# Feed-forward weights cast to bf16 scratch memory during the first stage of a transformer layer on 8 cores

## The chip, the cores and the metric

The program runs on one Trainium2 chip, on all 8 cores at once. Each core gets one sequence of 2048 rows of 1024 f32 numbers and all the weights, and computes its own output; the cores exchange nothing, though they share the chip's memory. The time is device microseconds (us) of the slowest core.

## The reference

One layer with two parts, both with a residual sum:

```
x = x + attention(layernorm(x))     # 16 heads of 64, row i sees rows i-128 to i
x = x + ffn(layernorm(x))
attention: g = x Wg' + bg, v = x Wv' + bv; g against itself gives the scores,
           scaled by a "fitness" per row and by its sum over all 2048 rows, softmax, times v, times Wo', + bo
ffn:       h = relu(x W_fc')^2 (1024 -> 4096), y = h W_proj' (4096 -> 1024),
           output = number of spikes in 5 steps of a threshold recursion on y, over 5
```

All weights arrive as f32 in device memory. W_fc and W_proj are 16 MB each.

## The kernel before

The program is written out by hand, one instruction list per engine, tied together by semaphores. T = 2048 rows are 16 tiles t of 128 rows; NC = 8 is the number of 128-wide blocks of 1024, and NF = 32 that of 4096.

**First stage** (0 to about 197 us in the profile). For each tile SP (SyncE's DMA queue) loads 512 KB of x into one of the two buffers `xa` (L297), VectorE takes its statistics (L641) and normalizes it (L650), TensorE transposes it (L412) and multiplies it by Wg (L444) and, three tiles later, by Wv (L429). SP issues the load of tile t when tile t-2 has been normalized; VectorE reads it first in its statistics, in the loop turn after next. GpSimd (POOL) issues the loads of Wg, Wv and Wo at the start (L365, L373) and then has one multiplication per tile (`gh`, L380), which waits for VectorE's `inv_sb` (L682).

**Attention stage** (about 197 to 392 us). A loop over steps d, two for each tile of 128 rows and one after another with all engines in lockstep: TensorE does the scores (L502 to L508), the sums and the weighting by v (L526 to L535) and the product with Wo (L598, L601); ScalarE does the exponentials (L893); VectorE masks them (L726), divides (L759) and adds the residual `x` = product + `xr` (L748). `xr` is x again, loaded by SP two tiles ahead into one of two buffers (L303), behind the store of the finished tile (L330, 512 KB) on the same queue. In two of every four tiles VectorE also scales the keys (L717). Finished tiles are normalized and stored (`xtd`, L336). A late or slow `xr` stops L748, and behind it on VectorE L759, and so TensorE. During this stage POOL issues the weight loads of the feed-forward part as SBUF space comes free: `wfcA` (L384) when the first stage's last product is done, `wfcB` (L394, L397) and `wpA` (L388) after the 12th and the 20th weighting, `wpB` after the 28th, `wpC` and `wpD` after the last product with Wo. Each load reads f32 and writes bf16: the DMA engines cast on the way. All POOL loads are on one queue (q0), all loads and stores of SP on another (q1), and both run on the same 16 DMA engines. POOL's queue:

```
gp.wait_ge(s_V, NT)
for k in range(4):
    gp.dma_start(out=wfcA[:, 4096 * k:4096 * (k + 1)],
                 in_=wfcT[128 * k:128 * (k + 1), :]).then_inc(s_wfc, 16)
```

**Feed-forward stage** (about 392 us to the end). Four blocks of 512 rows, each 256 products for the first matrix (L552) and 256 for the second (L576), TensorE without a gap; ScalarE's relu (L899), VectorE's square (L733) and the spikes (L803, L808) lie beside it, and after the last block behind it.

Of the kernel before, what the change touches and what calls it, by code (L numbers as in the profile page):

```python
# [7 lines left out]
BF16 = mybir.dt.bfloat16  # L8
# [4 lines left out]
T, D, H, HD, FF = 2048, 1024, 16, 64, 4096  # L13
NT = T // 128
NC = D // 128
# [35 lines left out]
def build_core():  # L51
    nc = bass.Bass("TRN2", target_bir_lowering=False)
# [5 lines left out]
    wfcT = nc.dram_tensor("wfcT", [D, FF], F32, kind="ExternalInput")  # L58
    wprojT = nc.dram_tensor("wprojT", [FF, D], F32, kind="ExternalInput")
# [7 lines left out]
    constsI = nc.dram_tensor("constsI", [128, 4], F32, kind="ExternalInput")  # L67
    out = nc.dram_tensor("out", [T, D], F32, kind="ExternalOutput")
    x2d = nc.dram_tensor("x2d", [T, D], F32)
    xtd = nc.dram_tensor("xtd", [NT, 128, D], BF16)  # L70

    es = contextlib.ExitStack()

    def sem(name):
        return es.enter_context(nc.semaphore("sem_" + name))
# [5 lines left out]
    def at(name, off, n, dt):  # L81
        return nc.alloc_sbuf_tensor_at(name, [128, n], dt, offset=base + off)
# [37 lines left out]
    wfcB = at("wfcB", o, 4 * 4096, BF16)  # L120
# [56 lines left out]
    s_cst, s_bg, s_bo = sem("cst"), sem("bg"), sem("bo")  # L177
    s_wg = [sem("wg0"), sem("wg1")]
    s_wv = [sem("wv0"), sem("wv1")]
    s_wo, s_wfc = sem("wo"), sem("wfc")  # L180
    s_wp = [sem(f"wp{i}") for i in range(4)]
    s_x = [sem("x0"), sem("x1")]
    s_bn, s_mv, s_lv, s_rs, s_xn = sem("bn"), sem("mv"), sem("lv"), sem("rs"), sem("xn")
# [47 lines left out]
    def by_head(tensor, off, row):  # L231
        return bass.AP(tensor, off, [[row, 128], [1, H], [0, HD]])

    def heads(ap):
        return ap.rearrange("p (h d) -> p h d", h=H)
# [127 lines left out]
    def gpsimd_program(gp):  # L363
        def load_cols(dst, src, nh, s):
            gp.dma_start(out=dst[:].rearrange("p (c d) -> p c d", c=NC)[:, :, 512 * nh:512 * nh + 512],  # L365
                         in_=src[:].rearrange("(c p) d -> p c d", p=128)[:, :, 512 * nh:512 * nh + 512]
                         ).then_inc(s, 16)

        for nh in range(2):
            load_cols(wg_sb, wgT, nh, s_wg[nh])  # L370
        for nh in range(2):
            load_cols(wv_sb, wvT, nh, s_wv[nh])
        gp.dma_start(out=wo_sb[:].rearrange("p (c d) -> p c d", c=NC),  # L373
                     in_=woT[:].rearrange("(c p) d -> p c d", p=128)).then_inc(s_wo, 16)
        for t in range(NT):
            gp.wait_ge(s_inv, t + 1)
            gp.wait_ge(s_gh, t + 1)
            if t >= 2:
                gp.wait_ge(s_trh, n_ht["g2", t - 2] + 1)
            gp.tensor_tensor(heads(gh2[t % 2][:]), heads(ghat[t % 3][:]),  # L380
                             by_head(inv_sb, H * t, 256), ALU.mult).then_inc(s_g2, 1)
        gp.wait_ge(s_V, NT)
        for k in range(4):
            gp.dma_start(out=wfcA[:, 4096 * k:4096 * (k + 1)],  # L384
                         in_=wfcT[128 * k:128 * (k + 1), :]).then_inc(s_wfc, 16)

        def load_wproj(dst, f0, f1, s):
            gp.dma_start(out=dst[:].rearrange("p (j d) -> p j d", d=1024),  # L388
                         in_=wprojT[128 * f0:128 * f1, :].rearrange("(j p) d -> p j d", p=128)
                         ).then_inc(s, 16)  # L390

        gp.wait_ge(s_PV, 12)
        for k in range(4, 7):
            gp.dma_start(out=wfcB[:, 4096 * (k - 4):4096 * (k - 3)],  # L394
                         in_=wfcT[128 * k:128 * (k + 1), :]).then_inc(s_wfc, 16)
        gp.wait_ge(s_PV, 20)
        gp.dma_start(out=wfcB[:, 4096 * 3:4096 * 4], in_=wfcT[128 * 7:128 * 8, :]  # L397
                     ).then_inc(s_wfc, 16)
        load_wproj(wpA, 0, 8, s_wp[0])
        gp.wait_ge(s_PV, 28)  # L400
        load_wproj(wpB, 8, 20, s_wp[1])
        gp.wait_ge(s_O, 2 * NT)
        load_wproj(wpC, 20, 28, s_wp[2])
        load_wproj(wpD, 28, 32, s_wp[3])

# [527 lines left out]
    block = es.enter_context(nc.Block())  # L933
    block.sync(sync_program)
    block.gpsimd(gpsimd_program)
    block.tensor(tensor_program)
    block.vector(vector_program)
# [48 lines left out]
```

## Time and profile before

| | us |
|---|---|
| median of 3 runs (range) | 820.61 (818.62 to 822.11) |
| the profiled execution, its own time | 819.11 |
| its span on the slowest core (8 cores: 804.1 to 818.0) | 818.0 |
| TensorE busy in it | 738.5 (90%) |
| VectorE busy | 483.9 (59%) |
| ScalarE busy | 282.4 (35%) |
| GpSimd busy | 43.0 (5%) |

Every row below is of core 6, the slowest core of the profiled execution. Times count from the start of its span. Read a queue's share in the DMA view as the time that its packets took on the 16 DMA engines, over the length of the stretch. "Idle" is an engine's pause before a group, with what ended it.

### The profile page before, as it was taken

How to read it: one execution, taken by the hardware profiler on the slowest of the kernel's cores; microseconds unless marked ns; L12 is line 12 of the kernel's file. 1: busy time of each engine (PE TensorE's matmuls, PEld its weight loads, DVE VectorE, ACT ScalarE, POOL GpSimd, SP SyncE). 2: the span in 40 equal slices, each digit the busy share in tenths (PEclk: the TensorE clock that was granted, in tenths of full speed). 3: DMA queues.
4: the chain of work that ended last, by engine and by line, in shares of the span. 5: the costliest groups of instructions: out<-in, count | busy, mean ns of one | idle time of the engine just before them, and what ended most of it. 6: DMA issues, size and time to landing. Idle time of an engine off the chain costs nothing.

```text
span 818.0 us, 13181 instructions; the slowest of 8 cores (804.1 to 818.0 us)
## 1 busy us (share of the span) xinstructions
PE 738.5 (90%) x4544; PEld 358.0 (44%) x4544; DVE 483.9 (59%) x761; ACT 282.4 (35%) x449; POOL 43.0 (5%) x37
## 2 busy tenths in 40 slices
PE   0569999988899596998999999999999999999996
PEld 0235555543455253544444444444444444444442
DVE  0399999973698485765434664326563256643357
ACT  0246556645678484843420013300033200233000
POOL 2011121121000000000000000000000000000000
PEclk9989999999899797999999999999999999999998
DMA  9992111002969679794911220012210011200021
GB/s 167 201 168 74 54 52 52 28 0 66 156 181 192 196 165 255 171 277 97 261 53 30 74 81 23 1 52 65 91 52 0 1 52 65 91 0 1 14 91 52
DMA packets 30112, 75.71 MB, mean 93 GB/s; under 512 B 2912, under 2 KB 7136, under 8 KB 29024
## 3 DMA queue, kind: packets, MB, share of 16 engines
q1 hardware_dynamic: 19536, 51.80, 19.3%
q0 software_dynamic: 10512, 23.07, 18.3%
q8 instruction: 38, 0.62, 0.3%
q14 instruction: 26, 0.21, 0.1%
HBM read 76.96 MB, written 20.97 MB: 120 GB/s over the span
## 4 chain that ended last, share of the span: by engine, by line
PE 77%; DMA 9%; DVE 6%; issue 4%; ACT 3%; DVEq 0%; POOL 0%; SPq 0%; ACTq 0%; POOLq 0%
PE ps L552 27%; PE ps L576 25%; PE ps L429 7%; PE ps L444 6%; DMA xr<-xin 5%; DMA wg_sb<-wgT 3%; PE ps L601 3%; PE psT L412 3%; ACT e L893 2%; DVE cnt L808 1%; PE ps L526 1%; DVE x L748 1%; DVE pvT L759 1%; PE ps L456 1%; PE ps L459 1%
## 5 line engine op out<-in xcount | busy, mean ns | idle before, releaser
L899 ACT ACTIVATE frb<-ps 128x512 f32<-128x512 f32 x128 | 76.4, 597 | 312.7 <-PE ps L552 297.6
L733 DVE TENSOR_TENSOR hA<-frb 128x512 bf16<-128x512 f32 x96 | 64.8, 690 | 78.7 <-ACT frb L899 78.7
L808 DVE SCALAR_TENSOR_TENSOR cnt<-ps,cnt 128x512 bf16<-128x512 f32 x128 | 88.5, 692 | 16.1 <-DVE cnt L803 5.7
L576 PE MATMUL ps<-wpB,hA 128*128 128x512 bf16 x384 | 85.7, 379 | 0.0
L803 DVE TENSOR_SCALAR cnt<-ps 128x512 bf16<-128x512 f32 x32 | 22.0, 687 | 94.3 <-PE ps L576 94.3
L444 PE MATMUL ps<-wg_sb,xnT 128*128 128x512 bf16 x256 | 62.4, 399 | 6.1 <-ACT xnT L848 3.2
L552 PE MATMUL ps<-xT2a,wfcA 128*128 128x512 bf16 x256 | 65.7, 379 | 0.0
L552 PE MATMUL ps<-xT2a,wfcB 128*128 128x512 bf16 x256 | 65.7, 379 | 0.0
L552 PE MATMUL ps<-xT2b,wfcB 128*128 128x512 bf16 x256 | 65.7, 379 | 0.0
L552 PE MATMUL ps<-xT2b,wfcA 128*128 128x512 bf16 x256 | 65.7, 379 | 0.0
L601 PE MATMUL ps<-wo_sb,pvT 128*128 128x512 bf16 x256 | 65.6, 403 | 0.0
L893 ACT ACTIVATE e<-ps 128x1024 bf16<-128x1024 f32 (+1 forms) x64 | 60.2, 995 | 9.0 <-PE ps L508 9.0
L429 PE MATMUL ps<-wv_sb,xnT 128*128 128x512 bf16 x256 | 59.6, 387 | 0.8 <-ACT R L860 0.8
L726 DVE TENSOR_TENSOR e<-e,band_sb 128x1024 bf16<-128x1024 bf16 (+1 forms) x64 | 42.2, 671 | 30.5 <-ACT e L893 30.0
L576 PE MATMUL ps<-wpA,hA 128*128 128x512 bf16 x256 | 58.0, 379 | 0.0
L576 PEld LDWEIGHTS ps<-wpB,hA 128*128 128x128 bf16 x384 | 37.6, 98 | 45.3
L733 DVE TENSOR_TENSOR hB<-frb 128x512 bf16<-128x512 f32 x32 | 22.1, 692 | 33.1 <-ACT frb L899 33.1
L444 PEld LDWEIGHTS ps<-wg_sb,xnT 128*128 128x128 bf16 x256 | 25.2, 102 | 36.2 <-issue 12.2
L601 PEld LDWEIGHTS ps<-wo_sb,pvT 128*128 128x128 bf16 x256 | 26.1, 102 | 30.3 <-issue 5.8
L552 PEld LDWEIGHTS ps<-xT2b,wfcB 128*128 128x128 bf16 x256 | 25.1, 98 | 30.2
L552 PEld LDWEIGHTS ps<-xT2b,wfcA 128*128 128x128 bf16 x256 | 25.0, 98 | 30.2
L552 PEld LDWEIGHTS ps<-xT2a,wfcB 128*128 128x128 bf16 x256 | 25.0, 98 | 30.2
(96 smaller groups left out, 990.5 us busy)
## 6 DMA issues: line engine op xcount, KB each, us to landing
xa<-xin SPq DMA_DIRECT2D x16, 512.0 KB, 3.6
xr<-xin SPq DMA_DIRECT2D x16, 512.0 KB, 7.1
x2d<-x SPq DMA_DIRECT2D x16, 512.0 KB, 6.6
x2r<-x2d SPq DMA_DIRECT2D x16, 512.0 KB, 4.5
out<-ob SPq DMA_DIRECT2D x32, 256.0 KB, 2.0
wfcA<-wfcT POOLq DMA_DIRECT2D x4, 1024.0 KB, 22.9
xtd<-xt SPq DMA_DIRECT2D x16, 256.0 KB, 7.0
wfcB<-wfcT POOLq DMA_DIRECT2D x4, 1024.0 KB, 16.3
```

The source lines that it names most:

```text
L412: mm = te.transpose(dst[:, 128 * c:128 * c + 128], src[:, 128 * c:128 * c + 128], ident_sb[:])
L429: mm = te.matmul(bank(4 + nh), xnT[v % 5][:, 128 * k:128 * k + 128], wv_sb[:, 1024 * k + 512 * nh:1024 * k + 512 * nh + 512], start=(k == ...
L444: mm = te.matmul(bank(2 + nh), xnT[t % 5][:, 128 * k:128 * k + 128], wg_sb[:, 1024 * k + 512 * nh:1024 * k + 512 * nh + 512], start=(k == ...
L552: mm = te.matmul(bank(FB[F % 4]), wfc(k, f), rhs, start=(k == 0), stop=(k == NC - 1))
L576: mm = te.matmul(bank(y0 + nh), hid(f)[:, 128 * tti:128 * tti + 128], wproj(f, nh), start=(f == 0), stop=(f == NF - 1))
L601: mm = te.matmul(bank(nh), pvT[g % 2][:, 256 * c + 128 * (tt % 2):256 * c + 128 * (tt % 2) + 128], wo_sb[:, 1024 * c + 512 * nh:1024 * c + ...
L726: ve.tensor_tensor(e, e, shares(band_sb, u), ALU.mult).then_inc(s_m, 1)
L733: ve.tensor_tensor(hid(f), frb[F % 3][:], frb[F % 3][:], ALU.mult).then_inc(s_h, 1)
L803: ve.tensor_scalar(cnt[n % 2][:], y, TH[0], None, ALU.is_gt).then_inc(s_c, 1)
L808: op = ve.scalar_tensor_tensor(cnt[(n + k) % 2][:], y, TH[k], cnt[(n + k - 1) % 2][:], ALU.is_gt, ALU.add)
L893: sc.activation(shares(e_sb[u % 4], u), scores(u), AF.Exp).then_inc(s_e, 1)
L899: sc.activation(frb[F % 3][:], bank(FB[F % 4]), AF.Relu).then_inc(s_r, 1)
```

## The change

Two new tensors in device memory, `wfb` and `wpb`, hold bf16 copies of all of W_fc and of the first 2560 of the 4096 rows of W_proj. POOL issues 13 additional DMAs from device memory to device memory, one in each turn of its first-stage loop from t = 3 on, behind the multiplication of that turn. Each reads 2 MB of f32 and writes 1 MB of bf16. The loads of `wfcA`, `wfcB`, `wpA` and `wpB` then read the copies; `wpC` and `wpD` read the f32 weights as before. Two waits are new on POOL: for the 8 casts of W_fc before `wfcA`, and for the 5 of W_proj before `wpA`.

```diff
--- before.py
+++ after.py
@@ -67,6 +67,8 @@
     constsI = nc.dram_tensor("constsI", [128, 4], F32, kind="ExternalInput")
     out = nc.dram_tensor("out", [T, D], F32, kind="ExternalOutput")
     x2d = nc.dram_tensor("x2d", [T, D], F32)
+    wfb = nc.dram_tensor("wfb", [D, FF], BF16)
+    wpb = nc.dram_tensor("wpb", [2560, D], BF16)
     xtd = nc.dram_tensor("xtd", [NT, 128, D], BF16)
 
     es = contextlib.ExitStack()
@@ -177,7 +179,7 @@
     s_cst, s_bg, s_bo = sem("cst"), sem("bg"), sem("bo")
     s_wg = [sem("wg0"), sem("wg1")]
     s_wv = [sem("wv0"), sem("wv1")]
-    s_wo, s_wfc = sem("wo"), sem("wfc")
+    s_wo, s_wfc, s_cf, s_cp = sem("wo"), sem("wfc"), sem("cf"), sem("cp")
     s_wp = [sem(f"wp{i}") for i in range(4)]
     s_x = [sem("x0"), sem("x1")]
     s_bn, s_mv, s_lv, s_rs, s_xn = sem("bn"), sem("mv"), sem("lv"), sem("rs"), sem("xn")
@@ -379,23 +381,33 @@
                 gp.wait_ge(s_trh, n_ht["g2", t - 2] + 1)
             gp.tensor_tensor(heads(gh2[t % 2][:]), heads(ghat[t % 3][:]),
                              by_head(inv_sb, H * t, 256), ALU.mult).then_inc(s_g2, 1)
+
+            c = t - 3
+            if 0 <= c < NC:
+                gp.dma_start(out=wfb[128 * c:128 * (c + 1), :], in_=wfcT[128 * c:128 * (c + 1), :]
+                             ).then_inc(s_cf, 16)
+            elif c >= NC:
+                r = 512 * (c - NC)
+                gp.dma_start(out=wpb[r:r + 512, :], in_=wprojT[r:r + 512, :]).then_inc(s_cp, 16)
         gp.wait_ge(s_V, NT)
+        gp.wait_ge(s_cf, 16 * NC)
         for k in range(4):
             gp.dma_start(out=wfcA[:, 4096 * k:4096 * (k + 1)],
-                         in_=wfcT[128 * k:128 * (k + 1), :]).then_inc(s_wfc, 16)
+                         in_=wfb[128 * k:128 * (k + 1), :]).then_inc(s_wfc, 16)
 
         def load_wproj(dst, f0, f1, s):
             gp.dma_start(out=dst[:].rearrange("p (j d) -> p j d", d=1024),
-                         in_=wprojT[128 * f0:128 * f1, :].rearrange("(j p) d -> p j d", p=128)
+                         in_=(wpb if f1 <= 20 else wprojT)[128 * f0:128 * f1, :].rearrange("(j p) d -> p j d", p=128)
                          ).then_inc(s, 16)
 
         gp.wait_ge(s_PV, 12)
         for k in range(4, 7):
             gp.dma_start(out=wfcB[:, 4096 * (k - 4):4096 * (k - 3)],
-                         in_=wfcT[128 * k:128 * (k + 1), :]).then_inc(s_wfc, 16)
+                         in_=wfb[128 * k:128 * (k + 1), :]).then_inc(s_wfc, 16)
         gp.wait_ge(s_PV, 20)
-        gp.dma_start(out=wfcB[:, 4096 * 3:4096 * 4], in_=wfcT[128 * 7:128 * 8, :]
+        gp.dma_start(out=wfcB[:, 4096 * 3:4096 * 4], in_=wfb[128 * 7:128 * 8, :]
                      ).then_inc(s_wfc, 16)
+        gp.wait_ge(s_cp, 16 * 5)
         load_wproj(wpA, 0, 8, s_wp[0])
         gp.wait_ge(s_PV, 28)
         load_wproj(wpB, 8, 20, s_wp[1])
```

POOL's queue in the first stage, before (the rows are the multiplications of tiles 2 to 8; `gh_97` and `gh_98` are its two output buffers):

```order
L380 TENSOR_TENSOR gh_97<-ghat_95,inv_sb 128x1024
L380 TENSOR_TENSOR gh_98<-ghat_93,inv_sb 128x1024
L380 TENSOR_TENSOR gh_97<-ghat_94,inv_sb 128x1024
L380 TENSOR_TENSOR gh_98<-ghat_95,inv_sb 128x1024
L380 TENSOR_TENSOR gh_97<-ghat_93,inv_sb 128x1024
```

and the same place with the change (the first cast follows tile 3):

```order
L382 TENSOR_TENSOR gh_97<-ghat_95,inv_sb 128x1024
L382 TENSOR_TENSOR gh_98<-ghat_93,inv_sb 128x1024
L387 DMA wfb<-wfcT 32x16384
L382 TENSOR_TENSOR gh_97<-ghat_94,inv_sb 128x1024
L387 DMA wfb<-wfcT 32x16384
L382 TENSOR_TENSOR gh_98<-ghat_95,inv_sb 128x1024
L387 DMA wfb<-wfcT 32x16384
```

One cast stands between two multiplications; it is a move of 32 runs of 16384 numbers. The pattern goes on to the last tile, with L391 (`wpb<-wprojT`) in place of L387 for the last five.

POOL's queue from the last multiplication on, with the change:

```order
L382 TENSOR_TENSOR gh_98<-ghat_93,inv_sb 128x1024
L391 DMA wpb<-wprojT 32x16384
L395 DMA wfcA<-wfb 128x4096 x4
L405 DMA wfcB<-wfb 128x4096 x3
L408 DMA wfcB<-wfb 128x4096
L399 DMA wpA<-wpb 128x8x1024
L399 DMA wpB<-wpb 128x12x1024
L399 DMA wpC<-wprojT 128x8x1024
L399 DMA wpD<-wprojT 128x4x1024
```

The order of the loads is that of before; their source is new down to `wpB`. No other engine's list of instructions is changed.

## Rows read from the trace of the kernel before

**Rows 1.** The page, parts 1 and 4: busy time of TensorE; the chain that ended last, by line.

```profile
PE 738.5 (90%) x4544; PEld 358.0 (44%) x4544; DVE 483.9 (59%) x761; ACT 282.4 (35%) x449; POOL 43.0 (5%) x37
...
PE ps L552 27%; PE ps L576 25%; PE ps L429 7%; PE ps L444 6%; DMA xr<-xin 5%; DMA wg_sb<-wgT 3%; PE ps L601 3%; PE psT L412 3%; ACT e L893 2%; DVE cnt L808 1%; PE ps L526 1%; DVE x L748 1%; DVE pvT L759 1%; PE ps L456 1%; PE ps L459 1%
```

**Rows 2.** Chain of waits, 190 to 400 us, its two longest DMA pieces: start, us, what.

```profile
252.06 21.18 DMA xr<-xin
298.25 20.19 DMA xr<-xin
```

**Rows 3.** Timeline of SP's queue: the stores of finished tiles: start, us, what.

```profile
242.92 0.33 SPq L330 DMA_DIRECT2D x2d<-x  x1
...
251.65 0.32 SPq L330 DMA_DIRECT2D x2d<-x  x1
...
261.15 0.32 SPq L330 DMA_DIRECT2D x2d<-x  x1
...
277.82 0.32 SPq L330 DMA_DIRECT2D x2d<-x  x1
...
289.04 0.32 SPq L330 DMA_DIRECT2D x2d<-x  x1
...
297.83 0.33 SPq L330 DMA_DIRECT2D x2d<-x  x1
...
307.31 0.32 SPq L330 DMA_DIRECT2D x2d<-x  x1
...
323.01 0.32 SPq L330 DMA_DIRECT2D x2d<-x  x1
...
333.89 0.32 SPq L330 DMA_DIRECT2D x2d<-x  x1
```

**Rows 4.** Waits of VectorE, 240 to 330 us: total, times, longest.

```profile
DVE x L748 <- DMA xr<-xin: 13.5, 2, 7.3
```

**Rows 5.** Timeline of VectorE: the scaling of keys inside the first long interval.

```profile
265.53 0.61 DVE L717 TENSOR_SCALAR R<-R,scale 128x512 bf16<-128x512 bf16 x2
```

**Rows 6.** Timeline of POOL: weight loads issued in the attention stage.

```profile
245.64 1.60 POOL L394 DMA_DIRECT2D wfcB<-wfcT  x3 [45.73 <-PE ps L535]
...
292.28 0.90 POOL L388 DMA_DIRECT2D wpA<-wprojT  x1
```

**Rows 7.** DMA view, 245 to 275 us: queue: packets, MB, share of the 16 engines.

```profile
q0 software_dynamic: 432, 3.15, 66.3%
q1 hardware_dynamic: 1012, 3.09, 31.9%
```

**Rows 8.** Table by stage: length, busy time of each engine, clock, DMA share, GB/s.

```profile
100.00:150.00 50.00, 50.00 (x326) 26.07 (x325) 46.45 (x72) 29.44 (x49) 11.22 (x6) 1.00 0.18 56
...
245.00:275.00 30.00, 19.86 (x235) 11.25 (x233) 19.06 (x36) 19.76 (x31) 1.60 (x3) 0.92 0.99 209
...
275.00:280.00 5.00, 5.00 (x25) 2.05 (x24) 4.75 (x10) 1.02 (x2) 0.00 (x0) 0.50 0.47 170
```

**Rows 9.** DMA view, 60 to 150 us: the queue of SP, and its loads.

```profile
q1 hardware_dynamic: 1440, 5.24, 18.5%
...
xa<-xin SPq DMA_DIRECT2D x10, 512.0 KB, 3.5
```

**Rows 10.** Timeline of POOL: multiplications of tiles 3 and 15.

```profile
74.68 1.90 POOL L380 TENSOR_TENSOR gh<-ghat,inv_sb 128x1024 bf16<-128x1024 bf16 x1 [7.30 <-DVE inv_sb L682]
...
183.03 1.90 POOL L380 TENSOR_TENSOR gh<-ghat,inv_sb 128x1024 bf16<-128x1024 bf16 x1 [5.54 <-DVE inv_sb L682]
```

**Rows 11.** Timeline of SP's queue: the loads of two tiles of x.

```profile
79.04 0.33 SPq L297 DMA_DIRECT2D xa<-xin  x1
...
88.25 0.33 SPq L297 DMA_DIRECT2D xa<-xin  x1
```

**Rows 12.** Timeline of VectorE: the statistics that read the first of these.

```profile
93.81 1.27 DVE L641 BATCH_NORM_STATS2 st<-xa 128x6 f32<-128x512 f32 x2
```

**Rows 13.** Timeline of VectorE: the third late xr.

```profile
355.77 0.69 DVE L748 TENSOR_TENSOR x<-ps,xr 128x512 f32<-128x512 f32 x1 [2.19 <-DMA xr<-xin]
```

## The prediction

> **What bounds the kernel now.** I read the page first. TensorE is busy for 738.5 us of the 818.0 us span, and most of the chain that ended last is its own matmuls; the one foreign item of size after the start is a DMA, `xr<-xin`, with 5% [rows 1]. In order of time this item is two pieces of 21.18 and 20.19 us, at 252 and 298 us [rows 2]: both are the load of the residual rows for a later tile. How long anybody really stood still for them is told by the stores of finished tiles, one per tile on SP's queue [rows 3]. The reader should take differences: 8.73, 9.50, **16.67**, 11.22, 8.79, 9.48, **15.70**, 10.88 us. Two tiles took nearly twice the usual time, and the tile behind each took over 2 us too long. VectorE's waits agree: two waits for `xr`, 13.5 us in total, the longer 7.3 [rows 4]. The excess of the following tile is the clock: in 275 to 280 us the granted clock was 0.50, the lower of its two levels (1.2 and 2.4 GHz), after TensorE had stood still [rows 8].
>
> Why is `xr` late? POOL issued three loads of `wfcB` at 245.6 us and at 292.3 us `wpA`, right behind a fourth `wfcB` [rows 6]. In 245 to 275 us the DMA engines were 99% busy [rows 8], and the loads of weights (q0) took 66.3% of that for 3.15 MB, all of SP's traffic (q1) 31.9% for 3.09 MB [rows 7]. So 1024 KB of weights with a cast costs 0.663 x 30 / 3 = 6.6 us of the 16 engines, and a plain MB 0.319 x 30 / 3.09 = 3.1 us. The cast load reads two bytes for each that it writes, which is the factor.
>
> The first stage is the opposite. TensorE is busy in all of 100 to 150 us, at full clock, with a DMA share of 0.18 [rows 8]. Every 9.21 us SP loads a tile [rows 11], 1.67 us of the engines each (0.185 x 90 / 10) and 3.5 us to landing [rows 9].
>
> **The change, part by part: attention stage.** With bf16 sources I price a weight load as a plain one, 3.1 us per MB. The three `wfcB` loads then take 9.8 us of DMA time and not 19.9. Both queues are served in turns: an `xr` issued at 252.06 stands behind the store of its tile, 16 packets per DMA engine in all, and a weight packet (3 x 128 of them took 19.9 us on 16 engines) holds an engine 0.83 us, an SP packet of 4 KB at 3.1 us per MB some 0.20. Sixteen such pairs are 16.5 us of the 21.2 measured. With weight packets of half the time it is 9.8 us, and 12 to 14.5 with the same extra. VectorE wanted it at 273.24 - 7.3 = 265.9, which is 13.9 us after the issue. For the second piece: all that stands in both queues from 289 us is 3.15 MB of weights and some 3.7 MB of SP's traffic, 21 us together, so it is done by about 310; VectorE wanted `xr` at 298.25 + 20.19 - 6.2 = 312.2. Both waits go, with a margin of about 2 us or less, so I leave 1.0 us for a remainder.
>
> What is late next is the step itself. VectorE scales keys in the first long interval (at 265.53) [rows 5], as it does in the 9.50 and 9.48 us ones; so a long interval becomes 9.5, not 8.8. The gain is (16.67 + 15.70 - 2 x 9.5) + (11.22 + 10.88 - 2 x 8.76) = 13.4 + 4.6 = **18.0 us**. The third wait for `xr`, 2.19 us [rows 13], lies where TensorE has feed-forward products to do: I count nothing, at most 2.2.
>
> **First stage.** Thirteen casts are issued, the first at 74.68 + 1.90 = 76.6 us, one per tile, the last behind the multiplication at 183.03 [rows 10]. POOL had been idle for 7.30 us before such a multiplication, and a DMA issue costs it 0.5 to 1 us [rows 6, 10], so its own work stays hidden. The two new semaphore waits hold only POOL's later loads; the eighth cast is issued around 141 us, 50 us ahead of the wait for it.
>
> The unknown is T, what one cast of 2 MB read and 1 MB written costs, because nothing in this trace moves memory to memory. From below: the same read with an SBUF target, 6.6 us. From above: reading and writing behind one another, 6.6 + 3.3 = 9.9; by bytes at the memory (3 for each 2 of a cast load) it is 9.9 too. I take the middle, **8.3**: the rate of reading is set in the rows nearest to it [rows 7], but eight cores now also write.
>
> A tile of x must land in time. It is issued 2.46 us after the cast and read 93.81 - 79.04 = 14.77 us after its issue [rows 11, 12]. If it has to wait for the cast ahead, it lands T - 2.46 + 3.5 = T + 1.0 us after its issue; if T + 1.67 is over 9.21, the backlog grows by T - 7.54 a step. Eight loads of x follow a cast, so the last meets 7 such steps. What exceeds the slack is a delay of the first stage: 7 (T - 7.54) + T + 1.0 - 14.8 = **8T - 66.6**, nothing below T = 8.3. At 6.6 and at 8.3 it is 0; at 9.9 it is 12.6.
>
> Here the Trainium skill speaks against the change. By its page "HBM Reference" (Specifications) two cores share about 716 GB/s; two casts at once move 6.3 MB, estimated 8.8 us and a loss of 4 us. By "DMA: Bandwidth & Descriptors" (Latency and other measured facts), copies between HBM tensors reach 207 to 214 GB/s per direction: 2.1 MB read would take some 10 us, a loss of 12 to 14 us. No run here shows either; this trace has no such copy.
>
> **Sum.** 18.0 gained, 1.0 left of the waits, 0 in the first stage: 17.0 us less. Against the profiled execution's 819.1 that is 802.1; the median of the runs shown is 1.5 us higher, so I forecast **803.6 us**. The other cores carry the same long intervals and end within 14 us of this one, none above it.
>
> **The rivals.**
> - *Partly paid back.* A cast costs 9.9 us, the upper end. The first stage loses 12.6: 820.6 - 17.0 + 12.6 = 816.2. For it: the writes go to memory that is already being read, and the runs of 16384 numbers are long. Against: 80% of DMA time is free there.
> - *The first stage becomes bound by the casts (slower).* Place: `xa<-xin` behind `wfb<-wfcT`, seen as VectorE's wait at L641 in tiles 9 to 15. If T is twice a cast load, 13.2, because both ends are now in memory shared by cores, the loss is 39: 820.6 - 17.0 + 39 = 842.6. It decides from 8T - 66.6 = 17, so from T = 10.5. For it: T is unmeasured and the loss is steep in it. Against: q0 and q1 together reached 99% of the engines with plain cost per byte, which shows no slowing from the other seven cores that read at the same time.
> - *The residual stays late.* Turns between queues, not bytes, hold `xr`, and a bf16 packet holds an engine as long as an f32 one: no gain, 820.6. For it: `xr` waits per turn in my own account. Against: the two queues' cost per byte differs by the factor of bytes read, 6.6 to 3.3 per 1024 KB.
> - *The cast is not done in the first stage at all*, or loads read something else: excluded, as the order of POOL shows 13 casts there and the loads from the copies.
>
> **Chances.** Forecast 0.58, partly paid back 0.17, slower 0.12, residual stays late 0.08, and 0.05 for small effects that cancel. A measurement of this kernel can tell about 0.5%, 4.1 us, from no change. The forecast and nearly all of the partial case (a loss up to 12.9, T up to 9.9) are faster by more: 0.74. Within: the late residual, the cancelling effects, 0.01 from the edges, 0.14. Slower: 0.12. The range goes down to 797, where nothing remains of the waits and the third goes as well with the shorter 8.8 us tiles (18.0 + 1.4 + 2.2 = 21.6 less, and 2 for the spread between executions), and up to 819, which takes in the partial case with 3 us on top and leaves out the slower one and half of no change.
>
> **What would show it.** Right: differences of 9.5 and 8.8 us between the stores where 16.7 and 11.2 stood, no `xr` wait over 1 us before 330 us; the DMA share in 100 to 150 us near 1.0, stores of tiles as early as before, `xa` landing in 8 to 15 us; POOL's `wfcA` issued as before at about 198 us. Wrong: a wait `st<-xa` on VectorE and a first stage longer than 197 us (T over 8.3, to be read from the casts' share), or an `xr` piece of 20 us still in the chain. What matters is first the price of a memory-to-memory cast, then whether packets in turns or bytes delay `xr`.

## The result, and the profile after

| | before | with the change |
|---|---|---|
| median (range of the runs compared), us | 820.44 (818.62 to 822.11) | 837.1 (836.13 to 842.17) |
| ratio | | 1.022, 95% interval 1.0164 to 1.0276 |
| the profiled execution, its span | 819.11, 818.0 | 837.14, 836.1 |
| first loads of xr (end of the first stage) | 197.30 | 234.98 |

The changed kernel ran a fourth time in 945.66 us with one die at a clearly lower granted clock; such disturbed executions are left out of the medians and ratios here and below.

The change makes the kernel 2.2% slower. I had forecast 803.6 us, in a range that ended at 819. The page, parts 1 and 4, of the changed kernel (slowest core, now core 3; a line of SP or of POOL's multiplication has a number 2 higher than before, one of TensorE, VectorE or ScalarE 12 higher):

```profile
PE 735.3 (88%) x4544; PEld 357.2 (43%) x4544; DVE 484.7 (58%) x761; ACT 282.8 (34%) x449; POOL 49.4 (6%) x50
...
PE ps L564 26%; PE ps L588 25%; DMA xa<-xin 8%; PE ps L441 4%; PE ps L613 4%; DMA wg_sb<-wgT 4%; PE ps L456 3%; PE psT L424 3%; ACT e L905 3%; DVE cnt L820 1%; PE ps L538 1%; DVE pvT L771 1%; DVE st L653 1%; DVE x L760 1%; PE ps L610 1%
```

Where `xr<-xin` stood with 5% in the chain before [rows 1], `xa<-xin` stands now with 8%. The lines of SP's queue, start, length and what, show where time went and came from:

```profile
234.98 0.80 SPq L305 DMA_DIRECT2D xr<-xin  x2
262.75 0.33 SPq L332 DMA_DIRECT2D x2d<-x  x1
...
288.14 0.32 SPq L332 DMA_DIRECT2D x2d<-x  x1
...
297.64 0.32 SPq L332 DMA_DIRECT2D x2d<-x  x1
...
306.96 0.32 SPq L332 DMA_DIRECT2D x2d<-x  x1
...
315.60 0.32 SPq L332 DMA_DIRECT2D x2d<-x  x1
...
402.67 0.32 SPq L332 DMA_DIRECT2D x2d<-x  x1
```

The first row is the load that ends the first stage, 37.7 us later than before (197.30). The stores of tiles then follow each other at 9.50, 9.32 and 8.64 us: the first as before, the other two where 16.67 and 11.22 us stood [rows 3]. Where 15.70 and 10.88 us stood there are 9.34 and 8.64 now. From the first (262.75) to the last (402.67) it is 139.9 us, against 158.4 before (226.29 to 384.68): the attention stage is 18.5 us shorter. 37.7 - 18.5, and 1.2 us less between the first row and the first store, is 18.0, and the spans differ by 18.1. So the two stages account for the whole difference.

In the attention stage the three `wfcB` loads, 275 to 305 us, in the DMA view:

```profile
q0 software_dynamic: 432, 3.15, 26.9%
...
wfcB<-wfb POOLq DMA_DIRECT2D x3, 1024.0 KB, 9.8
```

They take 0.269 x 30 = 8.1 us of the engines, where the f32 ones took 19.9 [rows 7]. VectorE has no wait for `xr` at all on this core.

In the first stage VectorE waited for x, the piece that TensorE's next tile is made of. Its waits from 60 to 240 us (total, times, longest), and the landing of the loads of x in that stretch:

```profile
DVE st L653 <- DMA xa<-xin: 33.6, 2, 18.4
```

```profile
DMA to landing us min/median/max: 3.4/11.2/33.1
```

Before, these loads landed 3.5 us after their issue [rows 9]. The two longest pieces of the chain between 60 and 240 us are two of them:

```profile
98.70 33.10 DMA xa<-xin
...
165.95 29.93 DMA xa<-xin
```

and POOL's timeline shows what stood in the other queue at the first:

```profile
96.20 0.55 POOL L387 DMA_DIRECT2D wfb<-wfcT  x1
...
105.39 0.55 POOL L387 DMA_DIRECT2D wfb<-wfcT  x1
112.80 1.89 POOL L382 TENSOR_TENSOR gh<-ghat,inv_sb 128x1024 bf16<-128x1024 bf16 x1 [6.86 <-DVE inv_sb L694]
114.64 0.54 POOL L387 DMA_DIRECT2D wfb<-wfcT  x1
141.54 1.90 POOL L382 TENSOR_TENSOR gh<-ghat,inv_sb 128x1024 bf16<-128x1024 bf16 x1 [26.35 <-DVE inv_sb L694]
143.39 0.55 POOL L387 DMA_DIRECT2D wfb<-wfcT  x1
```

The load of x issued at 98.70 landed at 131.8. The cast of 96.20 was ahead of it, but those of 105.39 and 114.64 were issued *after* it and went ahead all the same. Then, with x missing, VectorE and so POOL stood still; no cast followed until 143.39, the queue ran dry, and x landed. The DMA view of 102 to 128 us, from the landing of the load before (issued at 89.5) to the end of the last of these casts, has both queues:

```profile
q0 software_dynamic: 112, 2.62, 86.9%
q1 hardware_dynamic: 133, 0.52, 8.4%
```

On each of the 16 engines these are 7 packets of casts (5 of data, 2 that only signal the end of a cast) and 8.3 packets of x: about one for one. x has 8 data packets and one signal per engine, and its 0.52 MB took all of these 26 us.

The table by stage (columns as in [rows 8]):

```profile
100.00:150.00 50.00, 31.60 (x193) 16.51 (x192) 27.19 (x41) 17.94 (x29) 7.18 (x6) 0.80 0.76 110
120.00:130.00 10.00, 0.00 (x0) 0.00 (x0) 0.00 (x0) 0.00 (x0) 0.00 (x0) 0.56 0.98 122
```

In 120 to 130 us TensorE did nothing, while the DMA share was 0.98: the DMA engines were casting. The granted clock, 0.56 on average in this stretch and 0.50 in its second half, fell to its lower level on top, after TensorE had stood still. VectorE's waits are 33.6 of the 37.7 us that the stage lost; how much of the rest is the clock was not measured apart.

What did a cast cost? From 70 to 210 us:

```profile
q0 software_dynamic: 482, 10.55, 60.6%
```

84.8 us of the engines for 10.55 MB written, so 8.4 us per cast of 1.05 MB. In the stretch with nothing but casts (115 to 130 us):

```profile
q0 software_dynamic: 64, 1.57, 88.0%
```

The 64 packets here are 48 of 32 KB written and 16 that only signal, and they took 0.88 x 15 x 16 = 211 us of engine time: 4.4 us per data packet. That is the second number that matters. A load of x has 8 data packets on each engine, so it can meet up to eight of these, 35 us. The one of 98.70 met six, two of each of the three casts, 6 x 4.4 = 26 us of its 33. The first went by in the 3.4 us in which x still stood behind the load before it on its own queue, which landed at 102.1; the other five fill the 26 us to 128; 3.8 us more passed until its last packets had landed. The load of 165.95 met six as well (3.15 MB of casts from 166 to 194 us) and took 30.

Over the span q0 writes 36.70 MB in place of 23.07, and 13.6 MB more are read from the device memory and 13.6 MB more written to it, as the diff says.

### The profile page after: what moved, and what is told of

It is laid out like the page before. It is cut to its first block, busy times and chain, and to the rows that moved or that the text cites. A ratio compares the mean times of both kernels' runs of the same rounds, so it can differ in the third digit from the quotient of the medians.

```text
span 836.1 us, 13196 instructions; the slowest of 8 cores (815.5 to 836.1 us)
## 1 busy us (share of the span) xinstructions
PE 735.3 (88%) x4544; PEld 357.2 (43%) x4544; DVE 484.7 (58%) x761; ACT 282.8 (34%) x449; POOL 49.4 (6%) x50
## 3 DMA queue, kind: packets, MB, share of 16 engines
q0 software_dynamic: 9856, 36.70, 25.1%
## 4 chain that ended last, share of the span: by engine, by line
PE 71%; DMA 11%; DVE 8%; issue 5%; ACT 4%; DVEq 0%; POOL 0%; ACTq 0%; POOLq 0%; SPq 0%
PE ps L564 26%; PE ps L588 25%; DMA xa<-xin 8%; PE ps L441 4%; PE ps L613 4%; DMA wg_sb<-wgT 4%; PE ps L456 3%; PE psT L424 3%; ACT e L905 3%; DVE cnt L820 1%; PE ps L538 1%; DVE pvT L771 1%; DVE st L653 1%; DVE x L760 1%; PE ps L610 1%
## 5 line engine op out<-in xcount | busy, mean ns | idle before, releaser
L424 PE MATMUL psT<-ident_sb,xn 128*128 128x128 bf16 x128 | 11.0, 235 | 61.7 <-DVE xn L662 61.7
L613 PE MATMUL ps<-wo_sb,pvT 128*128 128x512 bf16 x256 | 61.8, 385 | 0.0
L653 DVE BATCH_NORM_STATS2 st<-xa 128x6 f32<-128x512 f32 x32 | 20.4, 679 | 52.4 <-DMA xa<-xin 52.4
L745 DVE TENSOR_TENSOR hB<-frb 128x512 bf16<-128x512 f32 x32 | 22.2, 692 | 33.1 <-ACT frb L911 33.1
L456 PEld LDWEIGHTS ps<-wg_sb,xnT 128*128 128x128 bf16 x256 | 25.2, 102 | 37.4 <-issue 13.2
L382 POOL TENSOR_TENSOR gh<-ghat,inv_sb 128x1024 bf16<-128x1024 bf16 x16 | 30.4, 1897 | 181.9 <-DVE inv_sb L694 181.9
L588 PEld LDWEIGHTS ps<-wpA,hA 128*128 128x128 bf16 x256 | 25.1, 98 | 30.2
## 6 DMA issues: line engine op xcount, KB each, us to landing
wfb<-wfcT POOLq DMA_DIRECT2D x8, 1024.0 KB, 14.5
wpb<-wprojT POOLq DMA_DIRECT2D x5, 1024.0 KB, 11.3
```

The lines of the kernel that those rows point to most:

```text
L424: mm = te.transpose(dst[:, 128 * c:128 * c + 128], src[:, 128 * c:128 * c + 128], ident_sb[:])
L456: mm = te.matmul(bank(2 + nh), xnT[t % 5][:, 128 * k:128 * k + 128], wg_sb[:, 1024 * k + 512 * nh:1024 * k + 512 * nh + 512], start=(k == ...
L588: mm = te.matmul(bank(y0 + nh), hid(f)[:, 128 * tti:128 * tti + 128], wproj(f, nh), start=(f == 0), stop=(f == NF - 1))
L613: mm = te.matmul(bank(nh), pvT[g % 2][:, 256 * c + 128 * (tt % 2):256 * c + 128 * (tt % 2) + 128], wo_sb[:, 1024 * c + 512 * nh:1024 * c + ...
L745: ve.tensor_tensor(hid(f), frb[F % 3][:], frb[F % 3][:], ALU.mult).then_inc(s_h, 1)
```

## The experiments

Two theories could explain it. **Turns**: each DMA engine serves the two queues packet by packet, and x pays for the size of the casts' packets, whenever casts are queued. (The expectations below count eight such packets per load of x, as I did then; the trace has six.) **Bytes**: 8.4 us per cast and 1.7 per load of x are 10.1 in a step of 9.2, so the stage is bound by the DMA engines. The measured time is the median; the ratio to before (with its 95% interval) comes with it and is the better number, since before was run again beside each group of experiments. The landing of x and the end of the first stage (first `xr` issue) are of the profiled execution's slowest core.

| run | packets of a cast (f32 read) | ratio (interval) | median us | x lands, longest, after 60 us | first stage ends |
|---|---|---|---|---|---|
| the change | 64 KB | 1.022 (1.0164 to 1.0276) | 837.1 | 33.1 | 234.98 |
| e1 | 16 KB, W_proj 4 KB | 0.9965 (0.9948 to 0.9982) | 817.49 | 20.8 | 211.79 |
| e8 | 8 KB, W_proj 4 KB | 0.9808 (0.9786 to 0.983) | 803.5 | 13.7 | 196.23 |
| e2 | 4 KB | 0.9824 (0.9804 to 0.9844) | 805.45 | 15.7 | 198.40 |
| e4 | 4 of 13 casts only | 0.98 (0.9778 to 0.9823) | 804.41 | 11.7 | 197.47 |

**e1, casts in 16 KB packets.** Spare columns keep the rows apart, so that they are not merged (shown in part; the casts of W_fc and the loads that read the copies change in the same way):

```diff
-    wfb = nc.dram_tensor("wfb", [D, FF], BF16)
-    wpb = nc.dram_tensor("wpb", [2560, D], BF16)
+    wfb = nc.dram_tensor("wfb", [D, FF // 4096, 4160], BF16)
+    wpb = nc.dram_tensor("wpb", [2560, 1088], BF16)
...
-                gp.dma_start(out=wpb[r:r + 512, :], in_=wprojT[r:r + 512, :]).then_inc(s_cp, 16)
+                gp.dma_start(out=wpb[r:r + 512, 0:D], in_=wprojT[r:r + 512, :]
+                             ).then_inc(s_cp, 16)
```

> The two scratch tensors get 64 spare columns per row, so that a cast is a move of rows of 4096 f32 (16 KB, W_fc) and 1024 f32 (4 KB, W_proj) instead of runs of 16384 (64 KB); bytes, order and waits are those of the change. Theory A (turns): a load of x alternates packet by packet with the casts on each of the 16 DMA engines; it has 8 packets per engine and each waits for one cast packet, 8 x 4.4 us with 64 KB packets (the change's load of x landed 33 us after its issue), 8 x about 1.2 us with 16 KB. So xa lands within about 12 us of its issue, under the slack of 14.8, the waits for xa after 60 us vanish (from 33.8 us in the profile of the change to under 2), the first stage ends at about 198 us instead of 235, and the time is 820.4 - 17 = about 803 us. Theory B (bytes): 8.1 us of all DMA engines per cast and 1.7 per load of x in a step of 9.2 us is simply too much, whatever the packets; then the waits stay near 34 us and the time stays near 839.

Landing of the loads of x, and the casts in the DMA view, 70 to 210 us:

```profile
DMA to landing us min/median/max: 3.4/15.9/20.8
```

```profile
q0 software_dynamic: 3390, 12.84, 78.8%
...
wfb<-wfcT POOLq DMA_DIRECT2D x8, 1024.0 KB, 17.4
```

Ratio 0.9965: some 21 us better than the change, in the direction of turns, but 14 us short of 803.5: VectorE's waits for x went from 33.6 to 9.8 us, not under 2. Bytes alone are refuted: the same bytes went in the same stage, and a cast even took more of the engines, 0.788 x 140 / 12.84 x 1.05 = 9.0 us. The 12 us expected for a landing was wrong; it took up to 20.8.

**e2, casts in 4 KB packets.** As e1, with `wfb` as [1024, 4, 1088], written in rows of 1024.

> As e1, but the W_fc casts too are moves of 1024 f32 (4 KB, so 512 rows per cast). Theory A (turns): a turn costs under 0.5 us, xa lands in 5 to 7 us, time about 803 us, as e1 or 1 us better. Theory B (bytes): near 839. A third theory (small packets cost more each: as the 4 KB reads of W_proj with 2 KB writes) would show as a DMA share of the casts above that of e1 and a time 2 to 10 us above e1's.

```profile
DMA to landing us min/median/max: 3.8/12.8/15.7
```

```profile
q0 software_dynamic: 6343, 12.61, 82.5%
...
wfb<-wfcT POOLq DMA_DIRECT2D x8, 1024.0 KB, 24.7
```

805.45 us: faster than before by 1.8%. The DMA time per cast is *higher* than in the change, 0.825 x 140 / 12.61 x 1.05 = 9.6 us, and with x it is 11.3 in a step of 9.2. There is a backlog, as bytes say; but it falls on the casts, which land after a median of 24.7 us (14.5 in the change), up to 40, and nobody waits for a cast before 197 us. VectorE waits for x only 1.0 us in total.

**e8, casts of W_fc in 8 KB packets**, otherwise e2.

> e1 with W_fc casts of 2048 f32 (8 KB packets), W_proj 4 KB. Theory A (turns): between e2 and e1: x lands in about 14 us, near the slack, time 806 to 812. Theory B (bytes): e1 and e2 differ by something else and no order by packet size is to be expected.

```profile
DMA to landing us min/median/max: 3.6/13.3/13.7
```

803.5 us, the lowest median of all, and no wait for x after 60 us; x lands in less than the slack of 14.8. I had put it between e1 and e2; it is level with e2, and both are level with e4, so below 8 KB there is nothing left to gain.

**e7, no spare columns.** The addresses of the change, 4 KB packets by going through the rows in another order (shown in part; the casts of W_fc change in the same way):

```diff
-                gp.dma_start(out=wpb[r:r + 512, :], in_=wprojT[r:r + 512, :]).then_inc(s_cp, 16)
+                gp.dma_start(out=wpb[r:r + 512, :].rearrange("(p j) d -> j p d", j=16),
+                             in_=wprojT[r:r + 512, :].rearrange("(p j) d -> j p d", j=16)
+                             ).then_inc(s_cp, 16)
```

> Control for e1 and e2: the scratch tensors without the 64 spare columns, as in the change; casts of W_fc and W_proj go through their rows in another order (every sixteenth 4 KB piece), so that packets are 4 KB as in e2. If packet size is what matters: 805.5 as e2, within 3. If the spare columns (other addresses) made e2 fast: near 839.

Ratio 0.9812 (0.9779 to 0.9845), from two executions of 802.6 and 804.8 us. The spare columns play no part. **e11** did the same with 8 KB packets for both matrices:

> The version that the runs point to: the change with all 13 casts in 8 KB packets and without spare columns (every sixteenth 8 KB piece in turn). As e8: about 803.5 us; the floor is e4's 804.4 less nothing, so 802 to 806.

808.21 us, ratio 0.9854 (0.9833 to 0.9874), x lands in at most 14.3 us and the first stage ends at 195.73, but in its profile VectorE waits for `xr` three times, 6.1 us in total and 2.8 of it by 240 us, while late casts still run (they land up to 41 us after their issue). In e8 these waits are 3.0 us. It is a little behind e8, and outside the 802 to 806 that I expected; why is not settled.

**e3, casts only; e4, loads only.** e3 reads `wfcT` and `wprojT` in all loads of the change. e4 leaves out 9 casts and reads one bf16 piece again and again, so that most of the feed-forward part is computed with wrong weights. The edit of e3 (shown in part; the other loads likewise):

```diff
-                         in_=wfb[128 * k:128 * (k + 1), :]).then_inc(s_wfc, 16)
+                         in_=wfcT[128 * k:128 * (k + 1), :]).then_inc(s_wfc, 16)
```

> All 13 casts in the first stage as in the change (64 KB packets), but the attention stage loads the f32 weights as before; the casts are wasted work. It gives the cost of the casts alone. Both theories of the change: first stage 15 to 40 us longer than before's, and the two long intervals of 16.7 and 15.7 us back in the attention stage: 820.4 + 19 + 18 = about 857 us. If the casts' gain and cost were not additive (for example if the later start of the attention stage moved the weight loads against the xr loads) it would be off by more than 4 us.

> Leaves out 9 of the 13 casts: only one piece of W_fc and 1536 rows of W_proj are cast (16 KB and 4 KB packets, one in every third tile), and every wfcA and wfcB load reads the same 1 MB bf16 piece, so the products of the feed-forward part are of wrong weights. It gives the gain of bf16 sources alone. Expected from the profile: no xr wait above 1 us, stores of finished tiles 8.1 to 9.5 us apart, first stage as before: 820.4 - 18 = about 802.5 us. If e1 comes out equal to it, its 13 casts cost nothing.

e3: 853.63 us, ratio 1.0393 (1.0343 to 1.0443), and its chain has both kinds of piece, two in the first stage and the first two in the attention stage:

```profile
88.77 33.06 DMA xa<-xin
154.74 33.49 DMA xa<-xin
292.92 19.20 DMA xr<-xin
335.90 17.77 DMA xr<-xin
```

e4: 804.41 us, ratio 0.98 (0.9778 to 0.9823). By the ratios the casts cost 3.9%, the loads gain 2.0%, and the sum, +1.9%, lies in the change's interval (+1.6% to +2.8%). So the two halves add up, within this interval.

**e5 and e10, x in halves.** The loads of x as two DMAs of 512 columns (twice the packets on each engine, same bytes), on e1 and on e2:

```diff
+        def load_x(t):
+            for h in range(2):
+                sp.dma_start(out=xa[t % 2][:, 512 * h:512 * h + 512],
+                             in_=xin[128 * t:128 * (t + 1), 512 * h:512 * h + 512]
+                             ).then_inc(s_x[t % 2], 16)
...
-            sp.dma_start(out=xa[t % 2][:], in_=xin[128 * t:128 * (t + 1), :]
-                         ).then_inc(s_x[t % 2], 16)
+            load_x(t)
```

> e1 (casts with 16 KB packets) with each load of x issued as two DMAs of 512 columns: 16 packets of 2 KB per DMA engine instead of 8 of 4 KB, same bytes, same casts. Theory A (turns): x needs 16 turns instead of 8 against cast packets of about 1.2 us; its landing goes from a median of 16.9 us in the first stage of e1 to about 28, beyond the slack of 14.8 in nearly every tile, VectorE's waits for xa after 60 us go from 9.8 to over 30 us, and the time from 817.5 to 835 or more. Theory B (bytes): unchanged, 817.5 within 3.

> e2 (cast packets of 4 KB) with each load of x as two DMAs of 512 columns, 16 packets of 2 KB per engine, as e5 did to e1. If a turn costs what the other queue's packet takes: 8 more turns at about 0.3 to 0.5 us are 2.4 to 4 us, x lands in 13 to 18 us and the time goes from 805.5 to 805.5 to 812. If splitting x costs by itself, whatever it alternates with, the loss is that of e5 over e1, 11.6 us, and the time is 817.

Landings of e5 and of e10 (here of each half):

```profile
DMA to landing us min/median/max: 2.8/11.5/28.1
```

```profile
DMA to landing us min/median/max: 2.8/11.9/19.8
```

e5: 825.63 us, ratio 1.0113 (1.0064 to 1.0162); its executions are spread from 819.9 to 831.1 us, and the profiled one is the 819.9, level with the 820.1 of e1's profiled one. e10: 813.02, ratio 0.9912 (0.9894 to 0.993). By the ratios the split costs 1.5% on e1 and 0.9% on e2, by the medians 8.1 and 7.6 us. Both losses are clear, and bytes would have given neither; but with e5's interval of half a per cent to each side they can't be told apart, so these two runs do not show that the split costs more beside larger packets. The longest landing grew by 7.3 us beside 16 KB packets and by 4.1 beside 4 KB, in one execution each. The sizes missed: e5 was to reach 835 and a median landing of 28 us, and e10 came 1 us above its range. A fixed cost of twice as many loads is a rival for both; a split without casts was not run.

**e6, one cast in flight.** The packets of the change, and before each cast a wait for the one before:

```diff
+            if 1 <= c <= NC:
+                gp.wait_ge(s_cf, 16 * c)
+            elif c > NC:
+                gp.wait_ge(s_cp, 16 * (c - NC))
```

> The change with 64 KB packets as they are, and a wait of POOL before each cast for the landing of the one before, so that never more than one cast (2 packets per DMA engine) is queued. Theory A (turns): a load of x can meet at most 2 to 4 cast packets of 4.4 us instead of 8, so it lands in 10 to 16 us instead of 33, the two waits of 18 us vanish but for 0 to 3 us per tile, and the time is 803 to 815 us. Theory B (bytes): the same 13 casts in the same stage take the same DMA time, and the time stays at 835 to 845. If POOL's wait instead holds up its own multiplication (gh) and TensorE behind it, the loss shows as TensorE's wait for POOL, not for xa.

```profile
DMA to landing us min/median/max: 3.4/7.8/11.3
```

```profile
POOL wfb L391 <- DMA wfb<-wfcT: 52.9, 7, 10.0
POOL wpb L395 <- DMA wpb<-wprojT: 28.3, 4, 7.3
POOL gh L382 <- DVE inv_sb L698: 27.0, 5, 8.0
```

814.06 us, ratio 0.9944 (0.9929 to 0.9959). With 64 KB packets as they were, x landed in 11.3 us at most: it is the queue of several casts that gives x six turns to lose. A cast also became cheaper, 0.602 x 140 / 13.01 x 1.05 = 6.8 us of the engines, and 6.8 + 1.7 fits into a step of 9.2. So e6 alone would not refute bytes; e2 and e8 do. What is left of the loss has moved to POOL, which waited for casts and held up its own `gh`; the stage ended at 209.9 us.

**e9, half the bytes, same packets.** As e3, each cast with half its rows, one 64 KB packet per engine (shown in part; the casts of W_fc likewise):

```diff
-                gp.dma_start(out=wpb[r:r + 512, :], in_=wprojT[r:r + 512, :]).then_inc(s_cp, 16)
+                gp.dma_start(out=wpb[r:r + 256, :], in_=wprojT[r:r + 256, :]).then_inc(s_cp, 16)
```

> As e3 (casts made and not used, attention stage as before), but each of the 13 casts moves half of its rows: one 64 KB packet per DMA engine instead of two. Packets are as large as in the change, but cast and load of x now need about 4.1 + 1.7 us of the DMA engines in a step of 9.2, so no backlog can build. If large packets alone were the harm, x would still be late and the time above 830. If it takes large packets together with a backlog of casts: x lands in 5 to 10 us, the first stage ends at 197 to 198 us, and the time is that of before, 820 within 2.

```profile
DMA to landing us min/median/max: 4.0/6.9/8.0
```

```profile
100.00:150.00 50.00, 50.00 (x327) 26.01 (x325) 46.47 (x72) 29.78 (x48) 13.09 (x11) 1.00 0.70 116
```

820.02 us, ratio 0.9998 (0.9978 to 1.0017), 33.6 below e3. The first stage ends at 199.56, 2.3 us later than before and a little outside what I expected, and VectorE does not wait for x after 60 us. TensorE is busy in all of 100 to 150 us at full clock. With a DMA share of 0.70 and no backlog, 64 KB packets cost nothing that the time shows. Beside it e8, same stretch, with the share at 1.02:

```profile
100.00:150.00 50.00, 50.00 (x326) 25.88 (x323) 46.64 (x72) 30.18 (x51) 14.23 (x12) 1.00 1.02 152
```

TensorE is as busy. So neither large packets (e9) nor saturated engines (e8) are enough; the loss takes large packets and several of them queued.

## Why the prediction was wrong

- **What bounds the kernel, and the attention stage: right.** Both long intervals and the slow tiles behind them went, as said. Predicted 18.0 less 1.0 us, measured 18.5 in the profile, all of it in these four tiles (9.32 and 9.34 us for the long intervals, not 9.5; 8.64 behind them, not 8.76), and 2.0% (16 us) in e4. The three `wfcB` loads took 8.1 us, not 9.8.
- **The price of a cast: right, with some luck.** I took T = 8.3 us, the middle between 6.6 and 9.9, with no row that pointed there; it was 8.4 in the change. It is no constant: 6.8 with one cast in flight (e6), 9.0 with packets of 16 KB, 8.8 with 8 KB and 9.6 with 4 KB. The estimate from the Trainium skill's page "HBM Reference" (Specifications) was 8.8, that from its page "DMA: Bandwidth & Descriptors" (Latency and other measured facts) some 10; the change lies below both, and e1, e2 and e8 lie between them.
- **Where the delay falls: the step that failed.** "If it has to wait for the cast ahead, it lands T - 2.46 + 3.5": I let x stand behind the casts issued before it, as in one line. In the same text I had counted `xr` in turns, 16 of them at 0.83 us, and did not carry that over. The order listing showed 32 runs of 16384 numbers: 64 KB read per packet here, 16 KB in a `wfcB` load. In turns, x pays one packet of 4.4 us for each of its own as long as the casts' queue does not run dry, up to eight, also for casts issued after it; the two late loads met six each and landed after 33.1 and 29.9 us, where T + 1.0 says 9.4. 8T - 66.6 gave a loss of 0.6 us at T = 8.4; the first stage lost 37.7. The step is of the wrong kind and not only of the wrong size: e2 has a T of 9.6, for which the formula gives 10 us, and lost 1.
- **Slack.** The 14.8 us were right (e8 lives on it with 13.7). The load of 98.70 missed it by 18 and stopped the step, and the clock fell.
- **The rivals.** The slower one had the right place (`xa` behind `wfb`, in the same wait) and nearly the right time, 842.6, but by T = 13.2, which did not occur; what it named against itself, engines at 99% with plain cost per byte, spoke of T and not of who waits behind whom. So it came near by a cause that was not there. Its chance of 0.12 was too low, since I had looked for one way in which it could happen. The partial case, by T = 9.9, did not occur in the change. "Turns, not bytes, hold `xr`" was among the rivals for the attention stage, where a smaller packet came with the change; it belonged to the first stage, where a larger one did.
- **POOL's own work** stayed hidden, and the two added waits were met, as said; with one cast in flight (e6) it would not have been.

## What to carry to other kernels

In this kernel a background transfer on another queue harmed a load that had to land in time by the length of its packets (4.4 us each) times the number of turns in which the load met one (six, and at most the load's own eight), and not by its bytes: so look at the length of the contiguous runs (a memory-to-memory copy of whole rows merges them) and at how many such transfers can be queued while the load is out. With W_fc in 8 KB and W_proj in 4 KB packets (e8), the same casts cost nothing that the time shows, and the change is worth 1.9% (803.5 us) instead of costing 2.2%. And price a delay by who is behind whom at each packet, not by total load: with small packets the backlog fell on the casts, for which nobody waited.

## What the runs showed of the hardware that I had not expected

- A cast from memory to memory in 64 KB packets took 8.4 us of all engines per 2.1 MB read and 1.05 MB written, in 8 KB packets (W_proj 4 KB) 0.797 x 140 / 13.3 x 1.05 = 8.8 and in 4 KB packets 9.6, with all eight cores doing it. With 64 KB packets and one cast in flight it took 6.8.
- Turns packet for packet fit the 64 KB packets (112 against 133 from 102 to 128 us), but not the small ones. In e8 the load of x issued at 103.9 us stood behind the one before it on its own queue until 107.9, 4 us; from 99 to 108 us q0 moved 216 packets and q1 144. In e2, with a load of x out all the time from 100 to 150 us, q0 moved 2353 packets and q1 743, over three to one. So part of the 13.7 and 15.7 us is x behind x; why the loads then move at that rate is open.
- With the change the cores of one execution ended their first stage between 211.7 and 235.0 us with the same program (before: 193.3 to 198.3), and VectorE's waits for x summed to 11.6 us on the first and 33.6 on the last of them. That this goes by how many casts happened to be queued when x was issued is likely, but no run shows it. The spread of all spans was 14 us before and 21 us with the change.
